# Sum of the GRU directions moved to GpSimd during the steps, Silu and gate product moved behind them

## The chip, the cores and the metric

The kernel runs on one core of one Trainium2 chip. The metric is the device time of one execution in microseconds (us). Before the change three runs took 1113.79, 1114.0 and 1120.24 us; the median is 1114.0.

## What is computed

The input is (8, 16, 16, 96) in float32, 8 sequences of 256 tokens with 96 channels. Four layers run one after the other on a residual stream: L0 (Fourier mixing and an MLP), L1 (a Toeplitz mixing over both axes), and L2 and L3, two layers of the same kind with weights of their own. The change touches only L2 and L3:

```
def gru_dir(x, wih, whh, bih, bhh, reverse):     # x flipped if reverse
    r = sigmoid(gx_r + gh_r); z = sigmoid(gx_z + gh_z)
    n = tanh(gx_n + r * gh_n)
    h = (1 - z) * n + z * h                      # 256 steps, one after the other
xn = layernorm(x); x_inner, z = split(xn @ w_in.T)
fwd = concat(gru_dir(x_inner, f_fw, forward), gru_dir(x_inner, f_rv, reverse))
bwd = flip(concat of the same two with b_fw, b_rv on flip(x_inner))
y = silu(fwd + bwd) * silu(z)
x = x + y @ w_out.T
```

So a layer has four recurrences of 256 steps. `fwd + bwd` adds, for each token, the state of one recurrence at step t to the state of another at step 255 - t.

## The kernel before

A GRU layer is written by `gru_layer` as three blocks, each with its own instruction streams, and all engines meet between two blocks. `gru_input` normalises the stream and computes the inputs of the recurrences and `gate` = Silu(z), [96 channels, 2 chunks, 2048 tokens]. `gru_steps` runs the 256 steps. `gru_output` multiplies by `w_out` (64 float32 matmuls of 96 columns into four PSUM banks) and adds the result to the stream; in L3 the four parts are also written to the output.

In `gru_steps` the four recurrences form two groups (`g` = 0, 1) of two, with 16 columns per group. A step `q` has a half for each group. TensorE adds the hidden state's products to sums in PSUM (high and low float16 parts of the state). ScalarE makes `reset`, `keep` and `renew` by Sigmoid and the candidate by Tanh. VectorE's stream is written out by hand for each half step: `candidate` (a scan, L1110), `rest` (the low float16 part of the other group's state, L1132), `kept_part` (L1117), and `new_state`, two scans that write the state as float16 (`h_hi`, L1124) and as float32 (`states`, L1126).

Steps are taken in blocks of STEPS = 8. From step 128 on, each further block of 8 steps completes 16 tokens of `fwd + bwd`, 8 on either side of the middle. Twelve small instructions of VectorE and four of ScalarE turn them into the product's operand, always one block late, at most one of VectorE's in a half step, put by `beside` between `kept_part` and `new_state`: `add_directions` (four, L1143) writes y, ScalarE's `sigmoid_of_y` (four, L1187) writes Sigmoid(y) to `s_tok`, `apply_y` (four, L1148) multiplies `gate` by y, and `apply_gate` (four, L1152) multiplies `s_tok` by that. Each works on 96 partitions x 8 sequences x 8 tokens. The last block has no steps beside it: its twelve and four instructions run behind the last step, and the block ends with a wait on `gated`. `s_tok` lies in the memory of `lagged`, a tensor of L1 that is no longer needed. GpSimd has no instruction in `gru_steps`, and ScalarE none in `gru_output`.

Of the kernel before, what the change touches and what calls it, by code (L numbers as in the profile page):

```python
# [25 lines left out]
F32 = mybir.dt.float32  # L26
# [4 lines left out]
P = 128  # L31
# [849 lines left out]
def gru_layer(nc, d, layer, stream, ident, lagged, weights, stats, out_dram=None, stored=None):  # L881
    with ExitStack() as outer:
# [4 lines left out]

        s_tok = lagged[:].rearrange("p a n q -> p (a n q)")[0:C, 0:CHUNKS * TOKENS].rearrange("p (m b t) -> p m b t", m=CHUNKS, b=BATCH)
        w_out = sbo("w_out", [C, CHUNKS, C])
        w_loaded = outer.enter_context(nc.semaphore(f"{layer}_w_loaded"))  # L890
        with ExitStack() as ctx:
# [6 lines left out]
            gru_steps(nc, layer, weights, forward, states, gate, y, s_tok)  # L898
        gru_output(nc, layer, stream, s_tok, w_out, w_loaded, stats, out_dram, stored)
# [123 lines left out]
def gru_steps(nc, layer, weights, forward, states, gate, y, s_tok):  # L1023
# [8 lines left out]
    with ExitStack() as ctx:  # L1032
# [29 lines left out]


        y_ready, factors, gated = sem("y_ready"), sem("factors"), sem("gated")

        def part(q, i):

            return i % 2, (q, SEQ - q - STEPS)[i // 2]

        def count(q, i):  # L1070
            return 4 * ((q - SEQ // 2) // STEPS) + i + 1

        def of_tokens(x, q, i):
            m, t = part(q, i)
            return x[:, m, :, t:t + STEPS]

        def of_gate(q, i):
            m, t = part(q, i)
            return split_tokens(gate[:, m])[:, :, t:t + STEPS]

# [4 lines left out]
        with nc.Block() as block:  # L1085

            @block.vector
            def _(e):
# [46 lines left out]
                hist = [x[:, 1:, :, 1].rearrange("p t (j b) -> p t j b", b=BATCH) for x in states]  # L1135
                mates = [((0, 0), (1, 1)), ((0, 1), (1, 0))]

                def add_directions(q, i):
                    m, t = part(q, i)
                    end = SEQ - 1 - t - STEPS  # L1140
                    (g0, j0), (g1, j1) = mates[m]
                    mirrored = hist[g1][:, SEQ - 1 - t:end if end >= 0 else None:-1, j1, :]
                    e.tensor_tensor(y[:, m, :, t:t + STEPS].rearrange("p b t -> p t b"), hist[g0][:, t:t + STEPS, j0, :],  # L1143
                                    mirrored, ALU.add).then_inc(y_ready, 1)

                def apply_y(q, i):
                    e.wait_ge(y_ready, count(q, i))
                    e.tensor_tensor(of_gate(q, i), of_gate(q, i), of_tokens(y, q, i), ALU.mult).then_inc(factors, 1)  # L1148

                def apply_gate(q, i):  # L1150
                    e.wait_ge(factors, 2 * count(q, 3))
                    e.tensor_tensor(of_tokens(s_tok, q, i), of_tokens(s_tok, q, i), of_gate(q, i), ALU.mult).then_inc(gated, 1)  # L1152

                def beside(g, q):

                    n, before = 2 * (q % STEPS) + g, q - q % STEPS - STEPS
                    if before >= SEQ // 2 and n < 12:
                        (add_directions, apply_y, apply_gate)[n // 4](before, n % 4)

                for q in range(SEQ):  # L1160
# [3 lines left out]
                    beside(0, q)  # L1164
# [4 lines left out]
                    beside(1, q)  # L1169
                    new_state(1, q)  # L1170
                e.wait_ge(updated[0], SEQ + BEFORE[0])
                e.wait_ge(updated[1], SEQ + BEFORE[1])
                for work in (add_directions, apply_y, apply_gate):
                    for i in range(4):
                        work(SEQ - STEPS, i)
                e.wait_ge(gated, count(SEQ - STEPS, 3))

            @block.scalar
            def _(e):
# [9 lines left out]
                for q in range(SEQ):  # L1189
# [3 lines left out]
                    for g in range(GROUPS):  # L1193
# [12 lines left out]
                        if q >= SEQ // 2 + STEPS and 4 <= 2 * s + g < 8:  # L1206
                            sigmoid_of_y(q - s - STEPS, 2 * s + g - 4)
# [243 lines left out]
```

## Time and profile before

| what | us |
|---|---|
| median of three runs | 1114.0 |
| the profiled execution | 1120.24 |
| its span, first to last instruction | 1118.3 |
| candidate scans of L2, first to last start | 227.8 to 643.4 |
| candidate scans of L3, first to last start | 682.3 to 1097.9 |
| output matmuls of L3 | 1101.27 to 1115.2 |

The span is one execution with the profiler; the time of that execution is 1.9 us longer. In the rows below, PE is TensorE's matmul, DVE is VectorE, ACT is ScalarE, POOL is GpSimd. PEclk is the granted clock as a share of 2.4 GHz. L1110 is line 1110 of the kernel before. `L_y`, `L_states`, `L_gate` are the tensors of both layers under one name, `L2s_...` and `L2o_...` those of the steps and of the output of layer L2.

### The profile page before, as it was taken

Reading aid. Unit: us, or ns where it says so; the run is one execution under the profiler, and the core shown is the slowest. Engines: PE = TensorE matmul, PEld = TensorE weight load, DVE = VectorE, ACT = ScalarE, POOL = GpSimd, SP = SyncE. Lnnn points to the kernel's source line nnn. Section 1 sums busy time; section 2 is a strip of 40 time slices with the busy share of each in tenths; the row PEclk is TensorE's granted clock in tenths of the full one; section 3 lists DMA queues with packets and bytes.
Section 4 is the critical chain, followed back from the end, with each engine's and each line's share of the span. In section 5 each row is a group of like instructions: output and inputs, shape, how many; then the busy total and the mean of one; then the engine's idle time right before and its main releaser. Section 6 shows DMA issues by size and latency. Waiting matters only on the chain. (4 is left out here: it accounts for less than half of the span.)

```text
span 1118.3 us, 55387 instructions
## 1 busy us (share of the span) xinstructions
PE 1016.9 (91%) x22230; PEld 847.6 (76%) x22230; DVE 884.5 (79%) x6011; ACT 789.0 (71%) x4629; POOL 37.5 (3%) x21
## 2 busy tenths in 40 slices
PE   3685897999999999999999988999999999999997
PEld 2462687678888888888888766888888888888886
DVE  3646317678888888999999956888888899999994
ACT  4322382477887877888888728787778888888882
POOL 1003023000000000000000000000000000000000
PEclk9566898655555555555555556555555555555555
DMA  4002140000000000000000000000000000000001
GB/s 130 2 2 29 36 108 1 6 4 4 4 4 4 4 4 4 4 4 4 4 4 4 4 6 3 4 4 4 4 4 4 4 4 4 4 4 4 4 4 30
DMA packets 14942, 13.03 MB, mean 12 GB/s; under 512 B 12370, under 2 KB 13843, under 8 KB 14396
## 3 DMA queue, kind: packets, MB, share of 16 engines
q1 hardware_dynamic: 14684, 9.49, 3.7%
q8 instruction: 174, 2.85, 1.1%
q14 instruction: 84, 0.69, 0.2%
HBM read 8.65 MB, written 0.83 MB: 8 GB/s over the span
## 5 line engine op out<-in xcount | busy, mean ns | idle before, releaser
L1257 PE MATMUL L3s_reset_sum<-L3s_h_hi,L_w_hidden 97*128 97x8 f16 x2048 | 140.5, 179 | 11.7 <-DVEq L1101 0.4
L1257 PE MATMUL L2s_reset_sum<-L2s_h_hi,L_w_hidden 97*128 97x8 f16 x2048 | 140.4, 179 | 11.7 <-DVEq L1101 0.4
L1124 DVE TENSOR_TENSOR_SCAN L2s_h_hi<-L2s_renew,L2s_terms 96x32 f16<-96x32 f32 x512 | 113.1, 221 | 43.6
L1124 DVE TENSOR_TENSOR_SCAN L3s_h_hi<-L3s_renew,L3s_terms 96x32 f16<-96x32 f32 x512 | 113.1, 221 | 43.6
L1257 PEld LDWEIGHTS L3s_reset_sum<-L3s_h_hi,L_w_hidden 97*128 97x128 f16 x2048 | 95.1, 108 | 62.7 <-DVE L3s_h_hi L1124 15.0
L1257 PEld LDWEIGHTS L2s_reset_sum<-L2s_h_hi,L_w_hidden 97*128 97x128 f16 x2048 | 95.2, 108 | 62.7 <-DVE L2s_h_hi L1124 14.7
L1201 ACT ACTIVATE L3s_terms<-L3s_cand 96x16 f32<-96x16 f32 x512 | 111.7, 218 | 33.5
L1201 ACT ACTIVATE L2s_terms<-L2s_cand 96x16 f32<-96x16 f32 x512 | 111.7, 218 | 33.5
L1257 PE MATMUL L3s_cand_sum<-L3s_h_hi,L_w_hidden 97*128 97x8 f16 x2048 | 131.5, 175 | 2.6
L1257 PE MATMUL L2s_cand_sum<-L2s_h_hi,L_w_hidden 97*128 97x8 f16 x2048 | 131.5, 175 | 2.6
L1257 PE MATMUL L3s_keep_sum<-L3s_h_hi,L_w_hidden 97*128 97x8 f16 x2048 | 130.2, 174 | 0.0
L1257 PE MATMUL L2s_keep_sum<-L2s_h_hi,L_w_hidden 97*128 97x8 f16 x2048 | 130.1, 174 | 0.0
L1196 ACT ACTIVATE L3s_reset<-L3s_reset_sum 96x16 f32<-96x16 f32 x512 | 92.9, 181 | 44.3 <-PE L3s_reset_sum L1257 0.8
L1196 ACT ACTIVATE L2s_reset<-L2s_reset_sum 96x16 f32<-96x16 f32 x512 | 92.9, 181 | 44.3 <-PE L2s_reset_sum L1257 0.8
L1257 PE MATMUL L2s_reset_sum<-L2s_h_lo,L_w_hidden 96*128 96x8 f16 x1024 | 113.7, 185 | 0.2 <-DVE L2s_h_lo L1132 0.2
L1257 PE MATMUL L3s_reset_sum<-L3s_h_lo,L_w_hidden 96*128 96x8 f16 x1024 | 113.6, 185 | 0.2 <-DVE L3s_h_lo L1132 0.2
L1257 PE MATMUL L2s_keep_sum<-L2s_h_lo,L_w_hidden 96*128 96x8 f16 x1024 | 112.2, 184 | 0.0
L1257 PE MATMUL L3s_keep_sum<-L3s_h_lo,L_w_hidden 96*128 96x8 f16 x1024 | 112.2, 184 | 0.0
L1110 DVE TENSOR_TENSOR_SCAN L3s_cand<-L3s_reset,L3s_cand_sum 96x32 f32<-96x32 f32 x512 | 111.1, 217 | 1.1 <-ACT L3s_reset L1196 1.1
L1110 DVE TENSOR_TENSOR_SCAN L2s_cand<-L2s_reset,L2s_cand_sum 96x32 f32<-96x32 f32 x512 | 111.1, 217 | 1.1 <-ACT L2s_reset L1196 1.1
L1257 PE MATMUL L2s_cand_sum<-L2s_h_lo,L_w_hidden 96*128 96x8 f16 x1024 | 102.9, 174 | 0.0
L1257 PE MATMUL L3s_cand_sum<-L3s_h_lo,L_w_hidden 96*128 96x8 f16 x1024 | 102.8, 174 | 0.0
(257 smaller groups left out, 3256.9 us busy)
## 6 DMA issues: line engine op xcount, KB each, us to landing
L_wih_raw<-in_L_wih SPq DMA_DIRECT2D x2, 1152.0 KB, 11.4
lagged<-in_L_w SPq DMA_DIRECT2D x1, 1296.0 KB
L_w_hidden_raw<-in_L_whh SPq DMA_DIRECT2D x2, 576.0 KB
stream<-in_x SPq DMA_DIRECT2D x2, 384.0 KB, 3.8
out<-stream SPq DMA_DIRECT2D x4, 192.0 KB, 2.1
l_idft<-in_idft SPq DMA_DIRECT2D x1, 400.0 KB
rpe_lw<-in_rpe_lw SPq DMA_DIRECT2D x1, 384.0 KB
lagged<-coefs SPq DMA_DIRECT2D x16, 24.0 KB, 2.1
```

The costliest lines, as they stand in the source:

```text
L1110: e.tensor_tensor_scan(flat(cand[g][:, x]), flat(reset[g][:, x]), flat(cand_sum(g, p)[0:C, :, :, s]), 0.0, ALU.mult, ALU.add).then_inc(can ...
L1124: e.tensor_tensor_scan(flat(h_hi[g][0:C, x]), flat(renew[g][:, x]), flat(terms[g][:, x]), 0.0, ALU.mult, ALU.add).then_inc(hi_ready[g], 1)
L1196: e.activation(reset[g][:, x, :, 1], reset_sum(g, p)[0:C, :, s], ACT.Sigmoid).then_inc(advanced[g], 1)
L1201: e.activation(terms[g][:, x, :, 0], cand[g][:, x, :, 1], ACT.Tanh).then_inc(advanced[g], 1)
L1257: return e.matmul(dst, weights.hidden[0:rows, wp, GATES * (2 * g + j) + gate, :], rhs, start=False, stop=False, skip_group_check=True)
```

## The change

The small instructions beside the steps are taken out of VectorE's and ScalarE's streams. In `gru_steps` GpSimd now adds the directions, a block of 8 steps as soon as both groups have finished it, four additions one behind the other, and the last four behind the last step. In `gru_output` ScalarE applies Silu in place to y in four parts (two halves of the tokens x two chunks), VectorE multiplies each part by `gate` into a tensor `s_tok` of its own, and TensorE waits for both chunks of a half before its matmuls. TensorE first runs nine float16 matmuls of 512 columns into a spare bank, which nothing reads.

```diff
 # gru_steps, vector
-                hist = ...; mates = ...; def add_directions, apply_y, apply_gate, beside
                 for q in range(SEQ):
                     candidate(0, q)
                     rest(1, q - 1)
                     kept_part(0, q)
-                    beside(0, q)
                     new_state(0, q)
                     candidate(1, q)
                     rest(0, q)
                     kept_part(1, q)
-                    beside(1, q)
                     new_state(1, q)
-                e.wait_ge(updated[0], SEQ + BEFORE[0])
                 e.wait_ge(updated[1], SEQ + BEFORE[1])
-                for work in (add_directions, apply_y, apply_gate):
-                    for i in range(4):
-                        work(SEQ - STEPS, i)
-                e.wait_ge(gated, count(SEQ - STEPS, 3))
+            @block.gpsimd
+            def _(e):
+                hist = [x[:, 1:, :, 1].rearrange("p t (j b) -> p t j b", b=BATCH) for x in states]
+                mates = [((0, 0), (1, 1)), ((0, 1), (1, 0))]
+                for q in range(SEQ // 2, SEQ, STEPS):
+                    for g in range(GROUPS):
+                        e.wait_ge(updated[g], q + STEPS + (0, 1)[g])
+                    for t in (q, SEQ - q - STEPS):
+                        end = SEQ - 1 - t - STEPS
+                        for m in range(CHUNKS):
+                            (g0, j0), (g1, j1) = mates[m]
+                            mirrored = hist[g1][:, SEQ - 1 - t:end if end >= 0 else None:-1, j1, :]
+                            e.tensor_tensor(y[:, m, :, t:t + STEPS].rearrange("p b t -> p t b"),
+                                            hist[g0][:, t:t + STEPS, j0, :], mirrored, ALU.add)
 # gru_steps, scalar
-                        if q >= SEQ // 2 + STEPS and 4 <= 2 * s + g < 8:
-                            sigmoid_of_y(q - s - STEPS, 2 * s + g - 4)
-                for i in range(4):
-                    sigmoid_of_y(SEQ - STEPS, i)
 # gru_output
-        projected, added = sem("projected"), sem("added")
+        s_tok = sb("s_tok", [C, CHUNKS, BATCH, SEQ])
+        silu_done, gated, projected, added = sem("silu_done"), sem("gated"), sem("projected"), sem("added")
+        spare = ctx.enter_context(nc.psum_tensor(f"{layer}o_spare", [P, BANK], F32))
+        WARM = 9
             @block.vector
+                def apply_gate(h, m):
+                    e.wait_ge(silu_done, 2 * h + m + 1)
+                    e.tensor_tensor(s_tok[:, m, :, half_of(h)], y[:, m, :, half_of(h)],
+                                    gate[:, m].rearrange("p (b t) -> p b t", b=BATCH)[:, :, half_of(h)],
+                                    ALU.mult).then_inc(gated, 1)
+                apply_gate(0, 0)
+                apply_gate(0, 1)
+                apply_gate(1, 0)
+                apply_gate(1, 1)
+            @block.scalar
+            def _(e):
+                for h in range(2):
+                    for m in range(CHUNKS):
+                        part = y[:, m, :, half_of(h)]
+                        e.activation(part, part, ACT.Silu).then_inc(silu_done, 1)
             @block.tensor
+                for _ in range(WARM):
+                    e.matmul(spare[:], weights.hidden[:, 0, 0, :], weights.hidden[:, 0, 0:4, :], start=True, stop=True)
                 e.wait_ge(w_loaded, 16)
                 for k in range(NB):
                     h = k // 2
+                    e.wait_ge(gated, CHUNKS * (h + 1))
```

The first place is VectorE in layer L2 between two half steps of a block's beginning, before the change; `L2s_terms`, `L2s_h_hi` and `L_states` are the new state's operands and results.

```order
L1117 TENSOR_TENSOR L2s_terms<-L2s_keep,L_states 96x16 [waits L2s_advanced0]
L1143 TENSOR_TENSOR L_y<-L_states 96x8x8
L1124 SCALAR_TENSOR_TENSOR L2s_h_hi<-L2s_renew,L2s_terms 96x32 [waits L2s_advanced0]
L1126 SCALAR_TENSOR_TENSOR L_states<-L2s_renew,L2s_terms 96x32
L1110 SCALAR_TENSOR_TENSOR L2s_cand<-L2s_reset,L2s_cand_sum 96x32 [waits L2s_advanced1]
```

After the change the second row is gone from VectorE, and GpSimd has four such rows for every block of 8 steps, with no other instruction between them. The second place is VectorE from the last step of L2 to the first addition to the stream; before:

```order
L1126 SCALAR_TENSOR_TENSOR L_states<-L2s_renew,L2s_terms 96x32
L1143 TENSOR_TENSOR L_y<-L_states 96x8x8 [waits L2s_updated1,L2s_updated0]
L1143 TENSOR_TENSOR L_y<-L_states 96x8x8 x3
L1148 TENSOR_TENSOR L_gate<-L_gate,L_y 96x8x8 [waits L2s_y_ready] x4
L1152 TENSOR_TENSOR lagged<-lagged,L_gate 96x8x8 [waits L2s_factors] x4
L1085 UNCONDITIONAL_BRANCH [waits L2s_gated]
L1305 UNCONDITIONAL_BRANCH [waits barrier_Pool_Activation_PE_DVE_SP_release]
L1310 TENSOR_TENSOR stream<-stream,L2o_bank 128x4x96 [waits L2o_projected]
```

and after:

```order
L1105 SCALAR_TENSOR_TENSOR L_states<-L2s_renew,L2s_terms 96x32
L1064 UNCONDITIONAL_BRANCH [waits L2s_updated1]
L1262 UNCONDITIONAL_BRANCH [waits barrier_Pool_Activation_PE_DVE_SP_release]
L1266 TENSOR_TENSOR L2o_s_tok<-L_y,L_gate 96x8x128 [waits L2o_silu_done] x4
L1277 TENSOR_TENSOR stream<-stream,L2o_bank 128x4x96 [waits L2o_projected]
```

Twelve small instructions before the meeting of the engines have become four of 1024 elements behind it. The third place is ScalarE from the last Tanh of L2 to the first table of the next layer, after the change; before, four instructions on `L_y` stood ahead of the first branch, and the second branch led straight to L154.

```order
L1159 ACTIVATE L2s_terms<-L2s_cand 96x16 [waits L2s_cand_ready1]
L1064 UNCONDITIONAL_BRANCH
L1282 UNCONDITIONAL_BRANCH [waits barrier_Pool_Activation_PE_DVE_SP_release]
L1287 ACT_TABLE_LOAD
L1287 ACTIVATE L_y<-L_y 96x8x128 x4
L1260 UNCONDITIONAL_BRANCH
L948 UNCONDITIONAL_BRANCH [waits barrier_Pool_Activation_PE_DVE_SP_release]
L154 ACT_TABLE_LOAD
```

A table load and the four Silus have come into the output block, behind the meeting of the engines. On TensorE, last, the output block of L2 after the change; before, the first matmul waited only for `w_out`, and the others for nothing.

```order
L1289 UNCONDITIONAL_BRANCH [waits barrier_Pool_Activation_PE_DVE_SP_release]
L1293 MATMUL L2o_spare<-L_w_hidden 128x512 x9
L1301 MATMUL L2o_bank<-L_w_out,L2o_s_tok 128x96 [waits L2o_gated,L2_w_loaded]
L1301 MATMUL L2o_bank<-L_w_out,L2o_s_tok 128x96 x7
L1301 MATMUL L2o_bank<-L_w_out,L2o_s_tok 128x96 [waits L2o_gated]
```

Nine matmuls and the waits for `gated` have come in.

## Rows read from the trace of the kernel before

**Rows 1.** The page, part 2: granted clock in 40 equal slices.

```profile
PEclk9566898655555555555555556555555555555555
```

**Rows 2.** Windows with the candidate scan alone (L1110), two stretches of L2.

```profile
230.00:430.00 200.00, 53.36 (x246) 0.50 0.02 4
460.00:640.00 180.00, 47.94 (x221) 0.50 0.02 4
```

**Rows 3.** Timeline of L2, one half step: start us, us, engine, instruction.

```profile
449.00 0.22 DVE L1110 TENSOR_TENSOR_SCAN L2s_cand<-L2s_reset,L2s_cand_sum 96x32 f32<-96x32 f32 x1
...
449.14 0.15 DVE L1132 TENSOR_TENSOR L2s_h_lo<-L_states,L2s_h_hi 96x16 f16<-96x16 f32 x1
...
449.21 0.17 DVE L1117 TENSOR_TENSOR L2s_terms<-L2s_keep,L_states 96x16 f32<-96x16 f32 x1
449.25 0.22 ACT L1201 ACTIVATE L2s_terms<-L2s_cand 96x16 f32<-96x16 f32 x1
449.29 0.26 DVE L1143 TENSOR_TENSOR L_y<-L_states 96x64 f32<-96x64 f32 x1
...
449.50 0.22 DVE L1124 TENSOR_TENSOR_SCAN L2s_h_hi<-L2s_renew,L2s_terms 96x32 f16<-96x32 f32 x1
...
449.64 0.19 DVE L1126 TENSOR_TENSOR_SCAN L_states<-L2s_renew,L2s_terms 96x32 f32<-96x32 f32 x1
...
449.82 0.22 DVE L1110 TENSOR_TENSOR_SCAN L2s_cand<-L2s_reset,L2s_cand_sum 96x32 f32<-96x32 f32 x1
```

**Rows 4.** Groups of VectorE, both layers: busy us, mean ns, idle before.

```profile
L1143 DVE TENSOR_TENSOR L_y<-L_states 96x64 f32<-96x64 f32 x128 | 32.7, 261 | 0.2
...
L1152 DVE TENSOR_TENSOR lagged<-lagged,L_gate 96x64 f32<-96x64 f32 x128 | 27.0, 215 | 0.1
```

**Rows 5.** Timeline of L2 from the last state scan to the output matmuls.

```profile
644.08 0.20 DVE L1126 TENSOR_TENSOR_SCAN L_states<-L2s_renew,L2s_terms 96x32 f32<-96x32 f32 x1
644.38 0.67 DVE L1143 TENSOR_TENSOR L_y<-L_states 96x64 f32<-96x64 f32 x4
...
645.59 0.63 DVE L1152 TENSOR_TENSOR lagged<-lagged,L_gate 96x64 f32<-96x64 f32 x4
...
646.77 13.94 PE L1323 MATMUL L2o_bank<-L_w_out,lagged 96*128 96x96 f32 x64 [3.47 <-PEq L1085]
```

**Rows 6.** Timeline between L0's blocks: GpSimd and VectorE at the same time.

```profile
98.13 3.43 POOL L427 TENSOR_TENSOR l_residual<-l_residual,mlp_b 128x1536 f32<-128x1536 f32 x1
...
98.48 0.25 DVE L129 RECIPROCAL mlpn_guess<-mlpn_root 128x16 f32<-128x16 f32 x1 [0.28 <-ACT mlpn_root L156]
98.77 2.82 DVE L130 TENSOR_TENSOR mlpn_work<-mlpn_guess 128x16 f32<-128x16 f32 x1
```

**Rows 7.** Groups of GpSimd, the smallest instructions.

```profile
L559 POOL TENSOR_TENSOR rpe_guess<-rpe_power,rpe_exponent 31x2 f32<-31x2 f32 x4 | 2.7, 684 | 49.3 <-DVE rpe_power L588 49.3
...
L1443 POOL MEMSET const-float32-1.0<- 128x1 f32 x1 | 0.1, 109 | 0.0
```

**Rows 8.** Groups of ScalarE and VectorE of the size of the new tail.

```profile
L981 ACT ACT_TABLE_LOAD x2 | 2.6, 1283 | 0.0
...
L324 ACT ACTIVATE l_spread<-l_spectrum,l_mask 96x1024 f32<-96x1024 f32 x4 | 4.3, 1135 | 0.0
...
L710 DVE TENSOR_TENSOR l_both<-l_both,l_u 96x512 f32<-96x512 f32 x8 | 5.5, 687 | 0.3
```

**Rows 9.** TensorE: windows (us, busy of PE, PEld, DVE, ACT, POOL, PEclk, DMA share, GB/s), one group.

```profile
122.00:124.00 2.00, 2.00 (x21) 2.00 (x20) 0.00 (x0) 0.20 (x1) 0.00 (x0) 1.00 0.00 0
...
662.40:667.30 4.90, 4.90 (x11) 1.96 (x11) 4.44 (x31) 3.02 (x7) 1.73 (x1) 0.50 0.13 32
667.30:678.00 10.70, 10.45 (x46) 5.43 (x45) 7.89 (x18) 9.02 (x16) 0.00 (x0) 1.00 0.00 0
...
1101.20:1115.20 14.00, 13.94 (x64) 13.73 (x64) 1.66 (x3) 0.00 (x0) 0.00 (x0) 0.50 0.16 44
...
L1018 PE MATMUL L2i_bank<-L_forward,L2i_gate_parts 96*96 96x512 f16 x24 | 5.3, 379 | 0.0
```

More of the change, by code:

```diff
@@ L878, in lo, with gru_layer @@
         e.wait_ge(self.lo_ready, 2)
-def gru_layer(nc, d, layer, stream, ident, lagged, weights, stats, out_dram=None, stored=None):
+def gru_layer(nc, d, layer, stream, ident, weights, stats, out_dram=None, stored=None):
     with ExitStack() as outer:
@@ L886, in gru_layer @@
         y = sbo("y", [C, CHUNKS, BATCH, SEQ])
-        s_tok = lagged[:].rearrange("p a n q -> p (a n q)")[0:C, 0:CHUNKS * TOKENS].rearrange("p (m b t) -> p m b t", m=CHUNKS, b=BATCH)
         w_out = sbo("w_out", [C, CHUNKS, C])
@@ L897, in gru_layer @@
             gru_input(nc, d, layer, stream, ident, weights, forward, gate, w_out, w_loaded, stats)
-            gru_steps(nc, layer, weights, forward, states, gate, y, s_tok)
-        gru_output(nc, layer, stream, s_tok, w_out, w_loaded, stats, out_dram, stored)
+            gru_steps(nc, layer, weights, forward, states, y)
+        gru_output(nc, layer, stream, gate, weights, y, w_out, w_loaded, stats, out_dram, stored)
 def gru_input(nc, d, layer, stream, ident, weights, forward, gate, w_out, w_loaded, stats):
@@ L1020, in _, with gru_steps @@
                     last.then_inc(projected, 1)
-def gru_steps(nc, layer, weights, forward, states, gate, y, s_tok):
+def gru_steps(nc, layer, weights, forward, states, y):
     with ExitStack() as ctx:
@@ L1061, in gru_steps @@
         zeroed = each("zeroed")
[L1064 to L1079, printed above, removed]
         RESET_ZEROED, KEEP_ZEROED = 0, 1
@@ L1133, in rest @@
                                     ALU.subtract).then_inc(lo_ready[g], 1)
[L1135 to L1158, printed above, removed]
                 for q in range(SEQ):
@@ L1183, in _ @@
                 e.wait_ge(prepared, PREPARED)
-                def sigmoid_of_y(q, i):
-                    e.wait_ge(y_ready, count(q, i))
-                    e.activation(of_tokens(s_tok, q, i), of_tokens(y, q, i), ACT.Sigmoid).then_inc(factors, 1)
                 for q in range(SEQ):
@@ L1285, in _, with gru_output @@
                         ahead(CAND, 0)
-def gru_output(nc, layer, stream, s_tok, w_out, w_loaded, stats, out_dram, stored):
+def gru_output(nc, layer, stream, gate, weights, y, w_out, w_loaded, stats, out_dram, stored):
     with ExitStack() as ctx:
@@ L1360, in build @@
         toeplitz(nc, d, stream, ident, lagged, lagged_loaded, weights, stats)
-        gru_layer(nc, d, "L2", stream, ident, lagged, weights[0], stats)
-        gru_layer(nc, d, "L3", stream, ident, lagged, weights[1], stats, out.rearrange("(t p) c -> p t c", p=P), stored)
+        gru_layer(nc, d, "L2", stream, ident, weights[0], stats)
+        gru_layer(nc, d, "L3", stream, ident, weights[1], stats, out.rearrange("(t p) c -> p t c", p=P), stored)
 def constants():
```

## The prediction

> **What bounds the kernel now.** I read the page first: its row of granted clocks says that TensorE runs at half clock for nearly everything after the first quarter of the span [rows 1]. That stretch is two GRU layers of 256 recurrent steps each, every step in two halves (one per group). The chain that ended last names only the last 1% (the output matmuls), so the steps must be read from windows of time. The candidate scan of VectorE runs once per half step, so its count in a window gives the pace: 246 in 200 us of the first half of layer L2, which is 0.813 us per half step, and 221 in 180 us of the second half, which is 0.8145 us [rows 2]. One count more or less in the second window moves it by 0.004 us, so the two paces are the same. This matters, because all that the change removes from the steps stands in the second half only.
>
> The timeline of one half step shows why [rows 3]. VectorE runs candidate (L1110), low part (L1132), kept part (L1117), new state twice (L1124, L1126), and the next candidate starts 0.82 us after the first. The new state waits for ScalarE's Tanh, which starts at 449.25 and lasts 0.22: it ends 0.03 us ahead of the new state's start at 449.50. The extra addition of L1143 stands between kept part and new state, in time in which VectorE would have waited for Tanh. So the pace is a chain of latencies through VectorE, TensorE and ScalarE; VectorE has room in it for one small instruction per half step, but no room for a delay of the scans: from new state to next candidate its instructions stand end to end (0.22, 0.20, next candidate at 449.82).
>
> Behind the steps a layer has a tail: the last state scan ends at 644.08 + 0.20 = 644.28; twelve small instructions of VectorE follow until 645.59 + 0.63 = 646.22; and the 64 output matmuls start at 646.77, 2.49 us behind the scan [rows 5].
>
> **What is removed.** VectorE's 128 additions at 261 ns and its 2 x 128 products at 215 ns (the row of L1152 stands for L1148 too), 32.7 + 2 x 27.0 = 86.7 us of busy time in all, and 128 Sigmoids on ScalarE [rows 4]. 15 of 16 blocks of them stand beside the steps. By the equal paces of both halves [rows 2] their removal gives 0; the bounds are +0.4 and -0.5 us for 240 half steps of a layer (0.8145 against 0.813, and one count more). The last block's 1.9 us are in the tail and counted there.
>
> **What is added beside the steps.** GpSimd now makes the additions: 15 blocks x 4 = 60 per layer beside the steps, 120 in all, and 4 more behind the last step of each layer. No row shows a GpSimd addition of 96 x 64. From below: a memset of one element takes 0.11 us, and 64 elements at the pace of the large addition (3.43 us for 1536, so 2.2 ns each) are 0.14, together 0.25 us [rows 6, 7]. From above: its TENSOR_TENSOR on 2 elements (a power) takes 0.684 us, with the 0.14 together 0.82 [rows 7]. I take 0.4, nearer to the lower end, since an addition is simpler than a power. The GPSIMD Engine Reference of the Trainium skill (section 3.1) has 4497 ns for 2048 elements of an addition; with the trace's 3.43 us for 1536 that makes an estimate of 0.36. Four additions of 0.4 in a block's 13 us are hidden as far as GpSimd's own time goes.
>
> They are not hidden from VectorE. While GpSimd's large addition runs from 98.13 to 101.56, a RECIPROCAL with one input takes its usual 0.25 us, but a TENSOR_TENSOR with two inputs in the same memory takes 2.82 us instead of some 0.18 and ends at 101.59, just behind the addition [rows 6]. Four of the five VectorE instructions of a half step (L1132, L1117, L1124, L1126) have two such inputs; only the candidate scan reads one of its inputs from PSUM. So each GpSimd addition can hold back one of them. What it costs is between 0 (it falls into the candidate scan, 0.14 us until the next instruction, or into the 0.29 us from kept part to new state, of which the kept part itself fills 0.17) and its whole length. A stall of the scans is lost for good, as nothing in the chain has slack. I take 0.2 us, half of the addition: half of it may fall into the free places. 120 x 0.2 = 24 us; the ends are 0 and, at 0.4, 48 us (98 with additions of 0.82).
> By the Trainium skill (SBUF — State Buffer, "Who interferes with whom") a VectorE instruction with two SBUF inputs and a GpSimd one that reads SBUF exclude each other, and the loser waits for the whole instruction. The row agrees. Taken at its word it speaks for the whole 0.4 and not for half of it, and that is a rival below.
>
> **What is added in the tail.** From the end of the last state scan: GpSimd starts after 0.10 us (as VectorE does, 644.38), four additions of 0.4 make 1.6, and the end of one block and the start of the next 0.55 (646.22 to 646.77) [rows 5]: the output block starts at 2.25. There ScalarE first loads a table, 1.28 us, and then runs Silu on 96 x 1024 four times; a ScalarE instruction of 1024 elements takes 1.135 [rows 8], so I take 1.1. VectorE's product of 1024 elements: 0.215 for 64 [rows 4] and 0.687 for 512 [rows 8] make 1.05 ns per element, so 1.2 us. The first half of the tokens needs two of each: 1.28 + 2 x 1.1 = 3.5 for both Silus, 3.6 with the first product in between, 4.8 after the second product, 4.9 with the signal. TensorE starts its output matmuls at 2.25 + 4.9 = 7.15 instead of 2.49: 4.7 us later. The second half of the tokens is ready some 2.4 us later, long before 32 matmuls at 0.218 (13.94 / 64 [rows 9]) have used the first. So only the start counts: 2 x 4.7 = 9.3 us. Its bounds by the addition's length are 8.1 (0.25) and 12.7 (0.82).
> The nine warm-up matmuls of 512 columns hide in that wait: 24 f16 matmuls of 512 columns took 5.3 us where the clock was full, 0.22 each, so some 0.44 at half clock, 4.0 us for nine, which is less than 4.9. I give them no effect on the clock: the output matmuls of before ran 14.0 us without a gap at a granted 0.50 and never rose [rows 9].
>
> **Sum.** 0 + 24 + 9.3 = 33.3 us. On the profiled execution (1120.2, span 1118.3) that makes 1153.5; it was 6.2 above the median of the three runs, so from the median 1114.0 + 33.3 = 1147.
>
> **Rivals.**
> 1. *The additions fall into free places.* In each half step VectorE needs no shared read in the candidate scan and waits for Tanh behind the kept part. For it: the size, 0.25 to 0.4 us; against it: GpSimd starts them when a scan is done, back to back, not in the gap. Then only the tail counts: 1114 + 9 = 1123.
> 2. *Each addition costs its full length.* 120 x 0.4 + 9 = 57, so 1171, more if an addition takes longer. For it: the stalled row ends exactly with the addition [rows 6].
> 3. *The clock rises in the tail.* The warm-up matmuls are 512 columns wide, as those of L988 were; with these the clock rose 4.9 us after TensorE began (662.4 to 667.3, granted 0.50 on the average, 1.0 directly behind) [rows 9]. At full clock 21 matmuls start in 2.00 us, nearly all of them 96 columns wide, f32 (L477): 0.10 each, so 64 take 6.6 us and not 13.9, and each layer gains 7.3 [rows 9]. Against it: 4.0 us are less than 4.9, and there is a wait of nearly 1 us behind them. With the stall as forecast this gives 1147 - 14.6 = 1133 (1140 in one layer alone). With no stall in the steps it is the case on the other side: 1114 + 9.3 - 14.6 = 1109. It decides the sign only if the additions cost less than (14.6 - 9.3) / 120 = 0.04 us each.
> The Trainium skill's page TensorE: Matmul & The Clock Gate (Part 1) has the clock at one of two levels and lets it rise with sustained TensorE work; by that rule the warm-up would do what rival 3 says. The rows of L988 agree, those of the output matmuls do not.
>
> **How the numbers follow.** The forecast as worked out (stall 0.1 to 0.4 per addition, half clock, 1130 to 1165): 0.53. Rival 1: 0.17. Rival 2 (above 1165): 0.15. Rival 3 with the stall: 0.10, without it: 0.05. Leaving 0.1 out at each end gives 1118 to 1175: the low end is below rival 1 and above the no-stall case of rival 3, the high end holds rival 2 at 0.4 us. About 1%, 11 us, is what a measurement can tell from no change. Slower by over 1% (above 1125): the forecast, rival 2, rival 3 with the stall, less a little, 0.75. Within 1%: rival 1 and most of the no-stall clock case, 0.22. Faster by over 1% (below 1103) needs more than all of these give: 0.03.
>
> **What the changed profile would show.** Candidate scans in a window of the second half of a layer fewer than in the first half, with about 0.2 x 4 / 16 = 0.05 us more per half step; VectorE instructions with two inputs longer than their usual 0.15 to 0.22 where GpSimd is busy; GpSimd additions of about 0.4 us; the first output matmul 7.1 us behind the last state scan; the granted clock 0.50 in the output stage. The forecast is wrong if the pace of the second half is that of the first (rival 1), if it is slower by 0.1 us or more (rival 2), or if the 64 output matmuls take some 7 us (rival 3).

## The result and the profile after

The changed kernel is slower: 1134.02 us, the median of 5 runs (1133.41 to 1138.72), against 1114.15 of the kernel before; the ratio is 1.0171, 95% interval 1.0144 to 1.0198. The profiled execution took 1135.26 us with a span of 1133.1, that of before 1120.24 and 1118.3, so 14.8 us in the spans. Where they lie is read from the first and last candidate scan of each layer. First the kernel after, VectorE, then the same instruction (there L1110) of the kernel before; the columns are ns (lowest/median/highest) and the first and last start.

```profile
L1089 DVE TENSOR_TENSOR_SCAN L2s_cand<-L2s_reset,L2s_cand_sum x512: 184/217/218, 222.8 to 644.0; 96x32 f32<-96x32 f32 x171
L1089 DVE TENSOR_TENSOR_SCAN L3s_cand<-L3s_reset,L3s_cand_sum x512: 184/217/218, 687.3 to 1108.6; 96x32 f32<-96x32 f32 x171
```

```profile
L1110 DVE TENSOR_TENSOR_SCAN L2s_cand<-L2s_reset,L2s_cand_sum x512: 216/217/218, 227.8 to 643.4; 96x32 f32<-96x32 f32 x171
L1110 DVE TENSOR_TENSOR_SCAN L3s_cand<-L3s_reset,L3s_cand_sum x512: 216/217/218, 682.3 to 1097.9; 96x32 f32<-96x32 f32 x171
```

The 512 half steps of a layer take 421.2 and 421.3 us and took 415.6 in both: +5.6 and +5.7. From the last scan of L2 to the first of L3 it is 43.3 instead of 38.9 (+4.4), from the last scan of L3 to the end of the span 24.5 instead of 20.4 (+4.1). That makes +19.8, which is what the medians differ by (19.9). The spans differ by 5.0 less, because the stages ahead of L2 were 5.0 us longer in the profiled execution of before (first scan at 227.8, not 222.8); no line of the change stands there. The clock goes with it: TensorE's granted clock from 105 to 114 us, ahead of L2, is 0.50 in the profile of before and 0.93 in that of after. The profiles of this study fall into the same two kinds: in seven the first scan is at 226.7 to 227.8 and the clock rises at 112.4 to 114.3 us, in five it is at 220.8 to 222.8 and the clock rises at 103.9 to 106.2. A step of the same size stands in about a third of the runs of the kernel before (1119 to 1121 instead of 1114 to 1117), of which only one was profiled. So where a median of few runs is some us off its sum, the stages of the profile are the better reading.

The steps first. The windows with the candidate scan alone (the columns of [rows 2]) show the place: the first half of L2 has the old pace, 200/246 = 0.813 us, the second half 200/240 = 0.833.

```profile
228.00:428.00 200.00, 53.25 (x246) 0.50 0.01 4
440.00:640.00 200.00, 51.36 (x240) 0.50 0.02 4
```

The group of GpSimd and the timeline of the kernel after, where one block of additions meets the steps of L2 (lines of VectorE and GpSimd):

```profile
L1138 POOL TENSOR_TENSOR L_y<-L_states 96x64 f32<-96x64 f32 x128 | 41.1, 356 | 843.1 <-DVE L_states L1105 843.1
```

```profile
457.31 0.20 DVE L1105 TENSOR_TENSOR_SCAN L_states<-L2s_renew,L2s_terms 96x32 f32<-96x32 f32 x1
...
457.49 0.22 DVE L1089 TENSOR_TENSOR_SCAN L2s_cand<-L2s_reset,L2s_cand_sum 96x32 f32<-96x32 f32 x1
...
457.65 1.28 POOL L1138 TENSOR_TENSOR L_y<-L_states 96x64 f32<-96x64 f32 x4 [12.11 <-DVE L_states L1105]
...
457.69 0.35 DVE L1096 TENSOR_TENSOR L2s_terms<-L2s_keep,L_states 96x16 f32<-96x16 f32 x1
...
458.07 0.32 DVE L1103 TENSOR_TENSOR_SCAN L2s_h_hi<-L2s_renew,L2s_terms 96x32 f16<-96x32 f32 x1
...
458.32 0.39 DVE L1105 TENSOR_TENSOR_SCAN L_states<-L2s_renew,L2s_terms 96x32 f32<-96x32 f32 x1
...
458.62 0.19 DVE L1089 TENSOR_TENSOR_SCAN L2s_cand<-L2s_reset,L2s_cand_sum 96x32 f32<-96x32 f32 x1
...
458.74 0.23 DVE L1111 TENSOR_TENSOR L2s_h_lo<-L_states,L2s_h_hi 96x16 f16<-96x16 f32 x1
...
458.89 0.16 DVE L1096 TENSOR_TENSOR L2s_terms<-L2s_keep,L_states 96x16 f32<-96x16 f32 x1
...
459.24 0.20 DVE L1105 TENSOR_TENSOR_SCAN L_states<-L2s_renew,L2s_terms 96x32 f32<-96x32 f32 x1
```

Compare it with [rows 3]. GpSimd starts 0.15 us behind the end of the state scan on which it waits, and its four additions run from 457.65 to 458.93. In that time the kept part takes 0.35 instead of 0.17, the two scans of the new state 0.32 and 0.39 instead of 0.22 and 0.19, the low part of the next half step 0.23 instead of 0.15. The candidate scan, whose one input is in PSUM, takes 0.19, no more than its usual 0.22. What the lengthened ones have in common is where they end. The kept part begins at 457.69 under the first addition, which ends at 458.01, and ends itself at 458.04. So it is in all blocks of both layers: every scan of a new state that begins under an addition ends 0.07 to 0.08 us behind the end of one, every such low part 0.02 to 0.03. They wait until the addition is over, as the two-input instruction of [rows 6] did. The next candidate starts at 458.62, 1.13 us behind the last one instead of 0.82; the one after it at 459.49, 0.87 behind that. Together some 0.37 us per block, and 15 blocks make the 5.6 us of a layer: 0.093 us per addition.

The tail of L2 in the same view; it answers to [rows 5].

```profile
644.64 0.19 DVE L1105 TENSOR_TENSOR_SCAN L_states<-L2s_renew,L2s_terms 96x32 f32<-96x32 f32 x1
644.98 1.28 POOL L1138 TENSOR_TENSOR L_y<-L_states 96x64 f32<-96x64 f32 x4 [12.11 <-DVE L_states L1105]
646.56 1.28 ACT L1287 ACT_TABLE_LOAD   x1 [2.09 <-PEq L1064]
...
646.59 4.00 PE L1293 MATMUL L2o_spare<-L_w_hidden 97*128 97x512 f16 x9 [2.74 <-PEq L1064]
...
647.85 3.90 ACT L1287 ACTIVATE L_y<-L_y 96x1024 f32<-96x1024 f32 x4
...
648.94 4.63 DVE L1266 TENSOR_TENSOR L2o_s_tok<-L_y,L_gate 96x1024 f32<-96x1024 f32 x4 [4.11 <-ACT L_y L1287]
...
651.44 13.94 PE L1301 MATMUL L2o_bank<-L_w_out,L2o_s_tok 96*128 96x96 f32 x64 [0.85 <-DVE L2o_s_tok L1266]
```

The last state scan ends at 644.83, and the output matmuls start at 651.44: 6.61 us behind it, where it was 2.49, so +4.1 per layer. The nine warm-up matmuls end at 650.59, TensorE then waits 0.85 us for VectorE's product, and the 64 output matmuls take 13.94 us as before, at half clock: the windows of this stretch (columns of [rows 9]) grant 0.50 in both parts.

```profile
646.50:651.50 5.00, 4.06 (x10) 1.29 (x10) 2.56 (x3) 4.93 (x5) 0.00 (x0) 0.50 0.00 0
651.50:665.50 14.00, 13.88 (x64) 13.64 (x64) 6.03 (x18) 0.25 (x1) 0.00 (x0) 0.50 0.00 1
```

### The profile page after: what moved, and what is told of

It reads as the page before. It is cut to its first block and busy times, and to the rows that moved or that the text cites. A ratio compares the mean times of both kernels' runs of the same rounds, so it can differ in the third digit from the quotient of the medians.

```text
span 1133.1 us, 55089 instructions
## 1 busy us (share of the span) xinstructions
PE 1026.5 (91%) x22248; PEld 850.9 (75%) x22248; DVE 857.8 (76%) x5635; ACT 783.1 (69%) x4511; POOL 78.6 (7%) x149
## 5 line engine op out<-in xcount | busy, mean ns | idle before, releaser
L1103 DVE TENSOR_TENSOR_SCAN L3s_h_hi<-L3s_renew,L3s_terms 96x32 f16<-96x32 f32 x512 | 114.5, 224 | 64.5
L1103 DVE TENSOR_TENSOR_SCAN L2s_h_hi<-L2s_renew,L2s_terms 96x32 f16<-96x32 f32 x512 | 114.4, 224 | 64.6
L1211 PEld LDWEIGHTS L3s_cand_sum<-L3s_h_hi,L_w_hidden 97*128 97x128 f16 x2048 | 94.2, 104 | 11.8 <-DVE L3s_h_hi L1103 10.5
L1211 PEld LDWEIGHTS L2s_cand_sum<-L2s_h_hi,L_w_hidden 97*128 97x128 f16 x2048 | 94.2, 104 | 11.6 <-DVE L2s_h_hi L1103 10.3
```

The costliest lines, as they stand in the source:

```text
L1103: e.tensor_tensor_scan(flat(h_hi[g][0:C, x]), flat(renew[g][:, x]), flat(terms[g][:, x]), 0.0, ALU.mult, ALU.add).then_inc(hi_ready[g], 1)
L1211: return e.matmul(dst, weights.hidden[0:rows, wp, GATES * (2 * g + j) + gate, :], rhs, start=False, stop=False, skip_group_check=True)
```

## The experiments

All medians stand beside the kernel before on the same chip, 1115.3, 1114.88 and 1116.53 us in the three series. "Steps" is the time from the first to the last candidate scan of a layer, 415.6 us before and 421.2 after.

**e1. The additions back on VectorE.** The rest of the change stays. In `gru_steps`, the block of GpSimd goes and VectorE calls an addition of its own:

```
+                def beside(g, q):
+                    n, done = 2 * (q % STEPS) + g, q - q % STEPS - STEPS
+                    if done >= SEQ // 2 and n < 4:
+                        add_directions(done, n)
...
                     kept_part(0, q)
+                    beside(0, q)
                     new_state(0, q)
```

> The changed kernel with one part undone: the additions go back to VectorE, one per half step between kept part and new state, the last four behind the last step; Silu, gate product and warm-up stay in the output block. If GpSimd's additions are what slows the steps (theory: 5.6 us per layer, 0.09 us per addition, by the candidate scans' first and last start, 421.2 us after against 415.6 before), the steps return to 415.6 us and the tail loses the 0.6 us by which four additions of VectorE (0.67) are shorter than four of GpSimd (1.28): 1134.0 - 11.2 - 1.4 = 1121.4. Rival: the steps are slower for another reason (the smaller streams of VectorE and ScalarE, the moved tensors): steps stay at 421 us and the time at 1132.6.

Measured: 1123.46 us (6 runs, 1121.16 to 1127.36), ratio 1.0068 (1.0041 to 1.0096). The steps are back to 415.8 us:

```profile
L1089 DVE TENSOR_TENSOR_SCAN L2s_cand<-L2s_reset,L2s_cand_sum x512: 216/217/217, 226.8 to 642.6; 96x32 f32<-96x32 f32 x171
```

Moving the 120 additions that stand beside the steps from one engine to the other is what the steps lose by. The removal of the Sigmoids and products alone gains nothing there, as the equal paces of [rows 2] said. The time that is left (1.0068 of 1115.3 is +7.6 us) is of the size of the tail: in the profile the output matmuls start 5.93 and 5.92 us behind the last state scan instead of 2.49, so 3.4 more in each layer.

**e2. Twice the additions on GpSimd.** Beside the steps each addition is made a second time, into a tile that nobody reads.

```
+                            for dst in (y, twice) if q < SEQ - STEPS else (y,):
+                                e.tensor_tensor(dst[:, m, :, t:t + STEPS].rearrange("p b t -> p t b"),
+                                                hist[g0][:, t:t + STEPS, j0, :], mirrored, ALU.add)
```

> The changed kernel with every addition of GpSimd beside the steps made twice, the second into a tensor that nothing reads (eight back to back per block). If each addition costs the steps the same 0.09 us, they lose 120 x 0.093 = 11.2 us more: 1145. If only the start of a burst costs (one collision per block, 0.37 us), the time stays at 1134. If the second four meet VectorE at worse places and cost their whole 0.32 us each: 1172.

Measured: 1145.28 us (4 runs, 1139.6 to 1149.01), ratio 1.0272 (1.0235 to 1.031). The steps take 425.6 us in L2 and 425.3 in L3: 4.4 and 4.0 us more than with one addition each, so 60 more additions cost 0.07 us apiece, where the first 60 cost 0.093. The loss grows with the time in which GpSimd adds, not with the number of places where it starts. That the median meets the expected 1145 is partly luck: that sum has 11.2 us more in the steps, and the profile has 8.4.

**e3. Writes without reads.** Beside the steps the four additions of a block are replaced by memsets of the same 96x64; the sum of the two directions is left out for those blocks, and only the last block is summed.

```
+                            if q < SEQ - STEPS:
+                                e.memset(y[:, m, :, t:t + STEPS].rearrange("p b t -> p t b"), 0.0)
+                                continue
```

> The changed kernel with GpSimd's additions beside the steps replaced by memsets of the same elements of y (the sum of the directions is left out there, the last four additions stay). GpSimd then reads nothing, with the same waits and the same writes. If the loss is contention for reading, as the Trainium skill has it (SBUF — State Buffer, Who interferes with whom: two SBUF inputs of VectorE against a GpSimd instruction that reads SBUF), the steps are free of it: 1134.0 - 11.2 = 1122.8. If writing, or the waits and signals, cost it: 1130 to 1134.

Measured: 1125.23 us (5 runs, 1122.67 to 1128.54), ratio 1.0075 (1.0047 to 1.0103); steps 415.6 us in both layers. The group of the memsets:

```profile
L1139 POOL MEMSET L_y<- 96x64 f32 x120 | 16.2, 237 | 829.1 <-DVE L_states L1105 829.1
```

The state scans that begin under a memset (30) take 0.195 us and the float16 scans (30) 0.22, as without it. So for these instructions neither the wait on the semaphores of the scans, nor GpSimd's writes, nor its instructions as such cost anything; what costs lies in its reads. That its writes are free holds no further than this: in the kernel before, a TENSOR_SCALAR of VectorE on 128x16 (L122, at 94.22) beside a memset of 128x6144 took 3.98 us and ended 0.03 us behind it.

**e4. More warm-up in the tail.** The only edit is `WARM = 20` instead of 9.

> The changed kernel with 20 warm-up matmuls instead of 9. At half clock they take 20 x 0.44 = 8.9 us and end 4.0 us after the gated product is ready (4.9 us into the block). Theory that 9 are too few for the clock to rise and 20 are enough: the clock rises in or right behind them, the 64 output matmuls take some 6.6 us instead of 13.9, and the time is 1134.0 - 2 x (7.3 - 2 to 4) = 1123 to 1127. Rival, the clock does not rise or falls again with the 96-column matmuls: 1134.0 + 2 x 4.0 = 1142.

Measured: 1128.57 us (4 runs, 1125.89 to 1131.14), ratio 1.0111 (1.0078 to 1.0145); the steps keep their 421.2 us. The warm-up starts at 645.83 in L2. Windows of its profile (columns of [rows 9]):

```profile
646.00:651.00 5.00, 5.00 (x13) 1.75 (x12) 2.82 (x3) 4.97 (x5) 0.00 (x0) 0.50 0.00 0
651.00:652.00 1.00, 1.00 (x6) 0.44 (x5) 1.00 (x2) 0.00 (x0) 0.00 (x0) 0.91 0.00 0
652.00:660.00 8.00, 8.00 (x69) 7.51 (x67) 4.68 (x16) 0.00 (x0) 0.00 (x0) 1.00 0.01 2
```

The granted clock goes from 0.50 to 1.00 at about 651.2, still in the warm-up, and stays there through the output matmuls, which take 7.28 us instead of 13.94. This is what rival 3 described; with nine matmuls it did not come in the profile of the changed kernel. The median lies 1.6 us above the expected 1123 to 1127; the profiled execution, 1125.89, lies inside.

**e5. One addition per half step.** Each of the four additions of a block waits for the state scan of another half step, so that none stands behind another.

```
+                            if q < SEQ - STEPS and n + m:
+                                i = 2 * n + m
+                                e.wait_ge(updated[(i + 1) % 2], q + STEPS + (i + 1) // 2 + (0, 1)[(i + 1) % 2])
```

> The changed kernel with GpSimd's four additions of a block taken apart: each waits for the next half step's state scan, so that each starts where the first of a burst starts now, in the candidate scan. In the burst of the changed kernel one half step was 1.13 us long and the next 0.87 instead of 0.81, of which the first addition lengthened only the kept part (0.35 instead of 0.17), which had 0.12 us to spare. Theory that the loss comes from additions that meet the state scans: alone, each costs at most 0.06 us, and the steps lose 120 x 0 to 0.06 = 0 to 7 us instead of 11.2: 1123 to 1130. Rival, each addition costs its 0.09 us wherever it stands: 1134.

Measured: 1127.45 us (4 runs, 1126.83 to 1132.78), ratio 1.0122 (1.0084 to 1.016); steps 418.0 us in both layers, so 2.4 us for 60 additions, 0.04 each. Its timeline in L2:

```profile
455.72 0.22 DVE L1089 TENSOR_TENSOR_SCAN L2s_cand<-L2s_reset,L2s_cand_sum 96x32 f32<-96x32 f32 x1
...
455.89 0.36 POOL L1141 TENSOR_TENSOR L_y<-L_states 96x64 f32<-96x64 f32 x1 [10.30 <-DVE L_states L1105]
...
455.93 0.35 DVE L1096 TENSOR_TENSOR L2s_terms<-L2s_keep,L_states 96x16 f32<-96x16 f32 x1
...
456.31 0.22 DVE L1103 TENSOR_TENSOR_SCAN L2s_h_hi<-L2s_renew,L2s_terms 96x32 f16<-96x32 f32 x1
...
456.57 0.19 DVE L1089 TENSOR_TENSOR_SCAN L2s_cand<-L2s_reset,L2s_cand_sum 96x32 f32<-96x32 f32 x1
```

The addition meets the kept part alone, which takes 0.35 instead of 0.17 and ends at 456.28, just behind the addition (456.25); all 119 kept parts that begin under an addition in this profile end 0.02 to 0.03 us behind it. Most of that falls into the wait for Tanh, and the next candidate comes 0.85 us behind the first instead of 0.82. So the free place of rival 1 exists. An addition that is sent into it still costs 0.04 us, and one that stands in a row of four costs 0.093.

**e6. One input instead of two.** Beside the steps GpSimd copies the first direction (96x64) and leaves the second one out, so the sum is missing in those blocks.

```
+                            if q < SEQ - STEPS:
+                                e.tensor_copy(y[:, m, :, t:t + STEPS].rearrange("p b t -> p t b"), hist[g0][:, t:t + STEPS, j0, :])
+                                continue
```

> The changed kernel with GpSimd's additions beside the steps replaced by copies of one of the two states into y (the second direction is left out of the sum there, the last four additions stay). GpSimd then reads one tensor instead of two, with the same writes. If the length of the reading decides, the loss is about in proportion to the length of the instruction: with copies of 0.25 us instead of 0.35, a loss of 4 to 8 us instead of 11.2, so 1127 to 1131. If any reading costs as much as the additions: 1134. If one tensor is read past VectorE without a stall: 1123, as with memsets.

Measured: 1128.11 us (4 runs, 1122.39 to 1130.5), ratio 1.0105 (1.0068 to 1.0142). The steps take 415.8 us in L2 and 415.7 in L3. Two views of its profile: the group, and lines of the timeline.

```profile
L1139 POOL COPY L_y<-L_states 96x64 f32<-96x64 f32 x120 | 26.2, 298 | 819.9 <-DVE L_states L1105 819.9
```

```profile
461.05 0.87 POOL L1139 COPY L_y<-L_states 96x64 f32<-96x64 f32 x4 [12.14 <-DVE L_states L1105]
...
461.10 0.22 DVE L1096 TENSOR_TENSOR L2s_terms<-L2s_keep,L_states 96x16 f32<-96x16 f32 x1
...
461.39 0.22 DVE L1103 TENSOR_TENSOR_SCAN L2s_h_hi<-L2s_renew,L2s_terms 96x32 f16<-96x32 f32 x1
...
461.54 0.23 DVE L1105 TENSOR_TENSOR_SCAN L_states<-L2s_renew,L2s_terms 96x32 f32<-96x32 f32 x1
...
461.71 0.22 DVE L1089 TENSOR_TENSOR_SCAN L2s_cand<-L2s_reset,L2s_cand_sum 96x32 f32<-96x32 f32 x1
```

The four copies fill 0.87 us, and in that time the kept part takes 0.22 and the state scan 0.23: 0.06 and 0.04 us more than usual, where the additions made it 0.18 and 0.20. The kept part ends at 461.32, ahead of the first copy's end (461.34): it does not wait for the copy as it does for an addition. Over all blocks the kept parts under a copy take at most 0.23 us, and the mean is 0.23 for the state scans. The pace does not lose by it: the next candidate comes 0.82 us behind the first. A loss in the steps in proportion to the length of GpSimd's instruction is not there, and reading alone is not enough for one. The median would have fitted it, but it is some 5 us above what steps and tail add up to, and in the profile these 5 us lie ahead of L2 (first scan at 226.7, where five of the eleven other profiles have 221 to 223), so the verdict rests on the scans and not on the median.

**e7. Warm-up behind the last step of the kernel before.** This leaves the changed kernel: the original, with 16 matmuls of 512 columns behind the last step of each layer, into a bank whose content is done with.

```
                         ahead(CAND, 0)
+                for _ in range(16):
+                    e.matmul(cand_bank[0][0][:].rearrange("p a c s -> p (a c s)"), weights.hidden[:, 0, 0, :],
+                             weights.hidden[:, 0, 0:4, :], start=True, stop=True)
```

> The kernel before with one addition: 16 matmuls of 512 columns (float16, into the bank of a candidate sum that is no longer read) behind the last step of each layer on TensorE, where it is idle for 3.5 us now. At half clock they last 6.9 us from 643.2, so the output matmuls start 3.9 us later than 646.8. If the clock rises in them as it did in the run with 20 and stays up for the output matmuls (7.2 us instead of 13.9), each layer gains 3.3 us, and 1114.2 becomes 1107.5. If it does not rise: 1114.2 + 2 x 3.9 = 1122.

Measured: 1105.81 us (10 runs, 1105.23 to 1113.59), ratio 0.9928 (0.9904 to 0.9952). It beats both kernels. TensorE in L2:

```profile
642.70 6.69 PE L1287 MATMUL L2s_cand_sum<-L_w_hidden 97*128 97x512 f16 x16
649.69 7.36 PE L1326 MATMUL L2o_bank<-L_w_out,lagged 96*128 96x96 f32 x64 [0.30 <-PEq L1085]
```

The clock rose in both layers; windows of L3, the end of the warm-up and the output stage (which answers to the window 1101.20:1115.20 of [rows 9]):

```profile
1099.00:1101.00 2.00, 1.83 (x8) 0.54 (x5) 0.00 (x0) 0.00 (x0) 0.00 (x0) 0.87 0.00 0
1101.20:1108.00 6.80, 6.80 (x62) 6.80 (x62) 1.66 (x3) 0.00 (x0) 0.00 (x0) 1.00 0.22 61
```

**e8. The same in two parts.** 8 matmuls behind the last step and 8 more at the start of the output stage, which is behind a break of 0.30 us in TensorE's work.

```
+                for _ in range(8):
+                    e.matmul(cand_bank[0][0][:].rearrange("p a c s -> p (a c s)"), weights.hidden[:, 0, 0, :],
+                             weights.hidden[:, 0, 0:4, :], start=True, stop=True)
...
+                for _ in range(8):
+                    e.matmul(spare[:], weights.hidden[:, 0, 0, :], weights.hidden[:, 0, 0:4, :], start=True, stop=True)
                 e.wait_ge(w_loaded, 16)
```

> The kernel before with the same 16 matmuls in two parts: 8 behind the last step (3.5 us, in TensorE's idle time) and 8 at the start of the output block. Between the two TensorE waits for the other engines for 0.3 to 0.6 us. If the gap does not hinder the rise, the time is that of 16 in a row, 1107.5; if it does, the clock rises in part of the runs only, and the median is up to 1122.

Measured: 1121.37 us (10 runs, 1116.5 to 1128.3), ratio 1.0051 (1.0024 to 1.0079). In the profiled execution the clock did not rise. TensorE in L2:

```profile
637.58 3.57 PE L1287 MATMUL L2s_cand_sum<-L_w_hidden 97*128 97x512 f16 x8
641.45 3.57 PE L1322 MATMUL L2o_spare<-L_w_hidden 97*128 97x512 f16 x8 [0.30 <-PEq L1085]
644.81 13.80 PE L1329 MATMUL L2o_bank<-L_w_out,lagged 96*128 96x96 f32 x64
```

The same 16 matmuls with one break of 0.30 us between them brought only their own time in both layers of this profile. The other nine executions were not profiled; their times, 1116.50 to 1128.3, all lie above e7's.

**e9. Both terms taken out.** The additions on VectorE (the first experiment) and `WARM = 16`.

> The changed kernel with its additions on VectorE beside the steps (as in e1_adds_on_vector) and 16 instead of 9 warm-up matmuls. It takes both terms of the loss out at once. Theory (the stall comes from GpSimd alone, the tail's wait is covered by the warm-up, and 16 dense 512-column matmuls raise the clock as they did in e7_before_warm_16): steps of a layer 415.8 us; the output matmuls start 1 to 2 us later than in e1, behind 16 matmuls of some 6.5 us, and take 7.3 us instead of 13.9, so 10 us less than e1's 1123.5: 1113, level with the kernel before. Rival (the clock rises only when the warm-up joins the steps without a break, as in e7): output matmuls 13.9 us, and 2 x 2 us more than e1: 1127.

Measured: 1114.84 us (10 runs, 1110.84 to 1117.08), ratio 0.9981 (0.9959 to 1.0002), level with the kernel before. TensorE in the tail of L2:

```profile
644.24 6.19 PE L1298 MATMUL L2o_spare<-L_w_hidden 97*128 97x512 f16 x16 [2.06 <-PEq L1064]
650.27 7.28 PE L1306 MATMUL L2o_bank<-L_w_out,L2o_s_tok 96*128 96x96 f32 x64
```

The steps take 415.2 and 415.3 us. The theory held: the changed kernel's loss is GpSimd's additions and the tail, and the tail is given back when the clock rises. The kernel with the early products and the warm-up (e7) stays ahead of it, by 0.5% in the ratios and by 2.6 us in the profiled spans (1111.6 and 1114.2). The tail shows where: e7's output matmuls start 5.86 and 5.00 us behind the last state scan, these 7.11 and 7.51. It is not the wait for Silu. The products of the first half are done at 648.94 in L2, and the output matmuls start at 650.27, behind the warm-up; but the warm-up stands in the output block here and starts 1.08 us behind the last state scan, where e7's starts 1.13 us ahead of that scan's end.

**e10. Twelve instead of sixteen**, in the kernel before: `range(12)` in the edit of e7.

> The kernel before with 12 instead of 16 warm-up matmuls behind the last step. They take 12 x 0.43 = 5.1 us at half clock, against a wait of 3.5 us that is there anyway. In e7 the clock rose some 6.3 us (L2) and 4.3 us (L3) behind the start of the warm-up. Theory (what counts is that TensorE has no long break, and the 96-column matmuls carry on what the warm-up began): clock rises in the first output matmuls, which take 7.5 to 9 us and start 1.5 us earlier than in e7: 1103 to 1107, as e7 or a little less. Rival (the rise must come while 512-column matmuls run): the clock stays at 0.50, output 13.9 us, start 1.9 us later than in the kernel before: 1118.

Measured: 1105.36 us (10 runs, 1103.84 to 1116.76), ratio 0.9911 (0.9883 to 0.994). In the profiled execution, which took 1116.76, both cases of the expectation came: TensorE in L2 and in L3.

```profile
642.76 5.28 PE L1287 MATMUL L2s_cand_sum<-L_w_hidden 97*128 97x512 f16 x12
648.34 13.94 PE L1326 MATMUL L2o_bank<-L_w_out,lagged 96*128 96x96 f32 x64 [0.30 <-PEq L1085]
```

```profile
1099.26 4.80 PE L1287 MATMUL L3s_cand_sum<-L_w_hidden 97*128 97x512 f16 x12
1104.36 7.36 PE L1326 MATMUL L3o_bank<-L_w_out,lagged 96*128 96x96 f32 x64 [0.30 <-PEq L1085]
```

In L3 the clock rose within the twelve (they took 4.80 us, and 5.28 at half clock), and the output matmuls kept it. In L2 it had not risen when they ended, and the output matmuls stayed at half clock. As in e8, a clock that was not up when the wide matmuls ended did not come up in the output matmuls, and with twelve it is not up every time. The median is that of e7 within what these runs can tell; four of its ten runs lie at 1109.66 to 1116.76, three of e7's ten at 1110.38 to 1113.59.

## Why the prediction was right in its sign and too high in its size

The time came 13 us under the forecast of 1147 and inside the range; its direction and the two causes of loss were as foretold, their sizes were not. Step by step:

- **What the removal is worth: nothing.** Right. With the additions on VectorE and the Sigmoids and products gone, the steps take 415.8 us, and 415.6 with them.
- **The length of an addition: 0.4 us.** Nearly right: 0.356, and 0.31 from one start to the next in a row (1.28 for four). The estimate from the GPSIMD Engine Reference of the Trainium skill (section 3.1), 0.36, agrees with the trace's 0.356.
- **That additions hold VectorE back.** Right, and shown: the steps lose nothing with the additions on VectorE, nothing with memsets on GpSimd, and more with twice the additions.
- **The stall, 0.2 us per addition, 24 us in all: mis-sized.** It measured 0.093, 11.2 us in all. I had taken half of an addition's length as lost. In the trace four additions in a row (1.28 us) lengthen four VectorE instructions by 0.18, 0.10, 0.20 and 0.08; the first falls largely into the wait for Tanh, and 0.37 of the 1.28 us are left, under a third. Each of the four waits to the end of an addition, as the stalled row of [rows 6] did, but it loses only the rest of the addition less the time that it would have taken anyway: 0.35 instead of 0.17 us for the kept part. With an addition of 3.43 us that own time does not count; with one of 0.36 it is half of it. In the pace the second half of L2 is 0.02 us per half step slower (0.833 against 0.813), where 0.05 was foretold.
- **The range.** "Stall 0.1 to 0.4 per addition, half clock, 1130 to 1165" does not follow from its own terms: with 9.3 for the tail these stalls give 1135 to 1171. The measured stall of 0.093 lies just below its band, and 1134.0 lies in the range because the range was drawn wider than the sum. That much was luck.
- **The tail, 4.7 us per layer, 9.3 in all: 4.1 measured, 8.2 in all.** The four additions took 1.28 us and not 1.6, and from their end to the output block it was 0.30 us, not 0.55; the wait behind the scan was 0.15, not 0.10. The chain of table load, two Silus and two products took 4.88 us from the table load to the first output matmul, and 4.9 were worked out, though a Silu was 1.045 where I took 1.1.
- **The clock, 0.50 in the output stage.** Right for the changed kernel's profiled execution. It was not certain: with the same nine matmuls, the output matmuls of L2 took 11.69 us in e1 and those of L3 12.02 in e2, so the clock was up for a part of them.
- **Rival 1** (free places, 1123) was half right: the places exist, and one addition per half step costs 0.04 us. Back to back they reach the scans. **Rival 2** (full length) is out as a price: the steps would have lost 21 us a layer. As a wait it came: the instruction that meets an addition waits until it ends, in [rows 6] and here. The Trainium skill (SBUF — State Buffer, "Who interferes with whom") lets the loser wait for the whole instruction of the other; the row of the large addition agrees with that, and so do the small ones, whose kept part ends 0.03 us behind the addition. By its rule a GpSimd instruction that only writes does not interfere with one of two inputs, and the memsets agree (415.6 us). The copies of e6 read, and do not fit the rule: the kept part did not wait for their end, and the steps lost 0.2 us a layer at most.
- **Rival 3** (the clock rises) did not happen in the changed kernel's profile, happened for a part of the output matmuls in two of the twelve tails with nine matmuls, and in full with 16 and 20 in a row. I had argued against it with 4.0 us being less than the 4.9 us after which it rose in [rows 9]. That argument was weak: the clock rose 3.9 us behind the start of the warm-up in L2 of e1, 3.6 in L3 of e2, and as late as 6.3 in L2 of e7. The other argument, the wait behind the warm-up, fits better: in e1 and e2 the output matmuls began behind that wait and lost the clock again. The price of the output matmuls at full clock, 6.6 us, should have been 64 x 0.10 = 6.4 by its own terms; 7.28 were measured, so a layer gains 6.7 and not 7.3.

## What to carry to other kernels

Small work may sit on the critical engine for free where it waits for another one anyway; moved to GpSimd, the same work took 0.09 us each from that engine, whose two-input instructions waited for GpSimd's two-input ones to end, so compare with what it costs where it is before it is called relief. If it must go there, send it one instruction at a time behind the event that opens the free place, and with one input if it can be had. And a wait of some us ahead of a block of matmuls is worth filling with wide ones without a break: with 16 of them the original kernel gained 0.7%, though their own time comes first; try the number, since twelve were enough in one layer and not in the other.

## What the runs showed that was not expected

- GpSimd's copy of 96x64 (one input, 298 ns) made the kept part and the state scan 0.06 and 0.04 us longer in the block shown and left the float16 scan as it was; its addition (two inputs, 356 ns) made them up to 0.20 longer. In the pace of the steps that is at most 0.2 against 5.6 us a layer. Why the second input counts for so much more than the fifth by which it lengthens GpSimd's instruction was not tested apart; the input left out is also the one that is read in mirrored order, and no run read that one alone.
- The f32 output matmuls of 96 columns never raised the clock by themselves (13.94 us at 0.50; 13.80 in e8), but kept it for all 64 once it was up at their start (7.28 to 7.37 us in e4, e7, e9, and in L3 of e10). Twice it was up for a part of them only. In L2 of e1 the nine warm-up matmuls had ended 0.85 us ahead of them, the clock was at 1.00 when they began at 649.33, and it fell back to 0.50 at 651.8 while they ran on. Windows of e1:

```profile
649.00:652.00 3.00, 2.67 (x23) 2.70 (x24) 2.97 (x5) 0.63 (x1) 0.00 (x0) 0.97 0.03 5
652.00:654.00 2.00, 2.00 (x12) 2.00 (x11) 0.69 (x4) 0.00 (x0) 0.00 (x0) 0.50 0.00 0
```

  What tells these cases apart stays open; no run here varied the break alone with the clock already up.
